# A pad behind each position's block in DRAM, and the projection's operands fetched on ScalarE's queue

## The diff under test

Each of the 16 position blocks of an image gets a pad behind it: 1184 float16 elements in `Y1` (2,368 bytes) and 13472 in `Gd` (26,944 bytes). The zeroing of the borders of `Y1` is cut into four times as many transfers, since the blocks no longer follow each other without a gap. The function `operands` moves from SyncE to ScalarE; there step t + 3 is issued at the end of the unit two units after the one in which TensorE ran step t, and the first three at the end of unit 8 of the body. The residual loads stay on SyncE, with a semaphore for each of their two buffers.

```diff
-Y1P = NG * Y1G
+Y1P = NG * Y1G + 1184
 Y1N = 16 * Y1P
 GDR = 2 * GW
+GDP = P * GDR + 13472
...
-GDN = KC * P * 32 * GW
+GDN = KC * 16 * GDP
...
-            rows = HID * 32 // 64
+            rows = HID * 2 // 4
             for par in range(RING):
                 for off, wide in ((0, 34), (1090, Y1W - 1090)):
-                    sp.dma_start(dram(a["Y1"], par * Y1N + off, [[Y1W * rows, 64], [Y1W, rows], [1, wide]]),
-                                 view(zero[:], 0, [[34, rows], [1, wide]], 64)).then_inc(zst, 16)
+                    for q in range(4):
+                        sp.dma_start(dram(a["Y1"], par * Y1N + q * rows * Y1W + off, [[Y1P, 16], [Y1W, rows], [1, wide]]),
+                                     view(zero[:], 0, [[34, rows], [1, wide]], 16)).then_inc(zst, 16)
...
-                sp.dma_start(dram(a["Gd"], (n % RING) * GDN + G // 8 * 16 * P * GDR + (G % 8 * 16 + S % 2) * GDR,
-                                  [[P * GDR, 16], [2 * GDR, 8], [1, GDR]]),
+                sp.dma_start(dram(a["Gd"], (n % RING) * GDN + G // 8 * 16 * GDP + (G % 8 * 16 + S % 2) * GDR,
+                                  [[GDP, 16], [2 * GDR, 8], [1, GDR]]),
                              gs[S % 3][:]).then_inc(g_out[S % 3], 16)
...
         @block.scalar
         def _(act):
             act.wait_ge(zpad, 3)
+
+            def operands(n, t):
+                it, k = t // KC, t % KC
+                if t == 0:
+                    for b in range(3):
+                        act.wait_ge(g_out[b], (n + 1) * (32 * NG // 3))
+                act.wait_ge(d_used[k], n * 16 + it + OPEN)
+                act.sem_inc(issued_act, 1)
+                at = position(it)
+                act.dma_start(gt[k][:], dram(a["Gd"], (n % RING) * GDN + (k * 16 + at) * GDP,
+                                            [[8 * GDR, 16], [GDR, 8], [1, GDR]])).then_inc(d_in[k], 16)
+                act.dma_start(yt[k][:], dram(a["Y1"], (n % RING) * Y1N + at * Y1P + k * 8 * Y1G + 1 + TP,
+                                            [[8 * Y1W, 16], [Y1W, 8], [1, 32 * TP]])).then_inc(d_in[k], 16)
...
+                        t = STEP_AT.get(((u - 2) // 9, (u - 2) % 9))
+                        if proj and t is not None and t + KC < STEPS:
+                            operands(n - 1, t + KC)
+                        if proj and u == 8:
+                            for t in range(KC):
+                                operands(n - 1, t)
...
             bodies(act, body)
+            for t in range(STEPS):
+                operands(N - 1, t)
```

More of the change, by code:

```diff
@@ L185, in _ @@
                                  dram(a["ws"], (32 * t + 16 * u) * 1024, [[1024, 16], [1, 1024]])).then_inc(s_in, 16)
-            sp.wait_ge(zst, 32 * RING)
+            sp.wait_ge(zst, 128 * RING)
         @block.gpsimd
@@ L628, in stage2 @@
         issued = sem("transfers_released")
+        issued_act = sem("operand_loads_released")
         x_in = sem("x_in")
@@ L657, in stage2 @@
         added = sem("projection_added")
-        r_in = sem("residual_in")
+        r_in = [sem(f"residual_in{b}") for b in range(2)]
         r_out = sem("residual_out")
@@ L779, in residual_in @@
                 sp.dma_start(res[i % 2][:].rearrange("p a b -> p (a b)"),
-                             dram(a["xs"], n * XIM + i * 16 * HW, [[XP, P], [1, 16 * HW]])).then_inc(r_in, 16)
+                             dram(a["xs"], n * XIM + i * 16 * HW, [[XP, P], [1, 16 * HW]])).then_inc(r_in[i % 2], 16)
             def residual_out(n, i):
@@ L809, in body @@
                         if proj and H == 0 and sub == 2:
-                            for t in range(KC):
-                                operands(n - 1, t)
+                            residual_in(n - 1, 0)
                         for v in range(3):
@@ L816, in body @@
                                     residual_out(n - 1, t // 12 - 1)
-                                if t + KC < STEPS:
-                                    operands(n - 1, t + KC)
+                                if (t + KC) % 12 == 0 and t + KC < STEPS:
+                                    residual_in(n - 1, (t + KC) // 12)
                     if after:
@@ L835, in _ @@
             gates_store(N - 1, 2 * NG - 1)
-            for t in range(KC):
-                operands(N - 1, t)
+            residual_in(N - 1, 0)
             for t in range(STEPS - KC):
@@ L840, in _ @@
                     residual_out(N - 1, t // 12 - 1)
-                operands(N - 1, t + KC)
+                if (t + KC) % 12 == 0:
+                    residual_in(N - 1, (t + KC) // 12)
             residual_out(N - 1, 3)
@@ L1053, in project @@
                 dve.wait_ge(d_used[KC - 1], n * 16 + it + 1 + OPEN)
-                dve.wait_ge(r_in, (n * 4 + it // 4 + 1) * 16)
+                dve.wait_ge(r_in[it // 4 % 2], (n * 2 + it // 8 + 1) * 16)
                 rows = view(res[it // 4 % 2][:], 2 * (it % 2) + it // 2 % 2, [[HW, 16], [4, 32]])
```

## The program it belongs to

```python
def _L1_conv_ref(x, w_in, fft_w, w1, w3, w5, w_out):      # HID = 192, P = 16
    x = _conv(x, w_in, 0, 1)                               # 64 -> 192 channels, 1x1
    ...                                                    # 16x16 patches
    xf = jnp.fft.rfft2(xp.astype(jnp.float32)) * fft_w     # a filter per channel
    xp = jnp.fft.irfft2(xf, s=(P, P))
    ...
    x1, x3, x5 = _conv(x, w1, 0, c), _conv(x, w3, 1, c), _conv(x, w5, 2, c)   # depthwise
    g = jax.nn.gelu(x1, approximate=False)
    return _conv(jnp.concatenate([g * x3, g * x5, x1], axis=1), w_out, 0, 1)  # projection to 64
x = x + _L0_conv_ref(_gn(x), L0_conv_gates)                # a dense 4x4 convolution
x = x + _L1_conv_ref(_gn(x), L1_conv_w_in, ...)
```

## The kernel as it stood

| What | Value |
|---|---|
| median of three runs | 9727.63 us (9713.8 to 9742.14) |
| the profiled execution: its time, its span | 9738.11 us, 9736.0 us |
| busy over the span: PE, DVE, ACT, POOL | 85%, 55%, 39%, 38% |
| 6000 to 8000 us: PE busy, ACT busy | 1724.50 us, 987.84 us |
| 6000 to 8000 us: granted TensorE clock, DMA share, GB/s | 0.94, 0.89, 244 |
| 9250 to 9736 us: PE busy, DMA share, GB/s | 381.69 us, 0.93, 295 |
| `gt<-Gd`, 768 issues of 552.0 KB | 7.2 us to landing (median) |
| `ct<-Y`, 384 issues of 576.0 KB | 9.3 us to landing (median) |

### One profiled run, no edit

The page is one execution under the profiler, slowest core; times in us unless marked ns, Lnnn a source line. Parts: engine busy times, 40 slices in busy tenths (PEclk is TensorE's granted clock), DMA queues, the critical chain, the costliest instruction groups (busy, mean ns, idle before and its releaser), DMA issues.

```text
span 9736.0 us, 193235 instructions
## 1 busy us (share of the span) xinstructions
PE 8227.6 (85%) x68304; PEld 4601.3 (47%) x68304; DVE 5355.9 (55%) x7025; ACT 3775.6 (39%) x5412; POOL 3653.5 (38%) x2637
## 2 busy tenths in 40 slices
PE   1999999997488889898888888898988888898986
PEld 1444444443355545454555555454545545454543
DVE  2222222221367666676766666676766666666762
ACT  0110111101255545444554545454544545444541
POOL 2211222111144444444444444444444444444431
PEclk6999999998699999999999999999999999999998
DMA  9366545662156988988888888988888898988998
GB/s 104 57 104 103 90 86 86 100 103 52 35 139 172 250 240 247 247 245 244 243 250 241 246 239 247 245 253 244 240 244 238 248 247 248 239 257 240 246 279 310
DMA packets 1295113, 1934.16 MB, mean 199 GB/s; under 512 B 113088, under 2 KB 900672, under 8 KB 1277696
## 3 DMA queue, kind: packets, MB, share of 16 engines
q1 hardware_dynamic: 1294208, 1922.54, 77.1%
HBM read 1141.36 MB, written 780.93 MB: 197 GB/s over the span
## 4 chain that ended last, share of the span: by engine, by line
issue 39%; POOL 25%; PE 5%; DVE 2%; DMA 2%; ACT 1%; SPq 1%; POOLq 0%; DVEq 0%; ACTq 0%
POOL gs L865 15%; POOL y L860 7%; POOL xn L854 3%; PE dw L1176 2%; DMA yt<-Y 1%; PE front L1135 1%; DVE cw L999 1%; PE pd L1195 1%; PE front L1145 0%; PE pd L1191 0%; PE mid L1161 0%; DVE f L1028 0%; SPq L740 0%; DVE g L1050 0%; PE front L1125 0%
## 5 line engine op out<-in xcount | busy, mean ns | idle before, releaser
L1176 PE MATMUL dw<-ct,cw 128*128 128x363 f16 x18432 | 3295.2, 327 | 0.0
L865 POOL TENSOR_TENSOR gs<-g,gs 128x1104 f16<-128x1104 f32 x768 | 1834.7, 2389 | 2765.8 <-ACT gs L941 2765.8
L1176 PEld LDWEIGHTS dw<-ct,cw 128*128 128x128 f16 x18432 | 1704.6, 100 | 1387.0 <-issue 508.4
L567 PE MATMUL psC<-xn,c_Wc 128*128 (+1 forms) x9216 | 2043.3, 384 | 133.1 <-DVE img L506 89.5
L1050 DVE TENSOR_TENSOR g<-dw,g 128x363 f32<-128x363 f32 x2304 | 1202.4, 530 | 789.9 <-PE dw L1176 711.9
L935 ACT ACTIVATE g<-mid,c_w1g 128x363 f32<-128x363 f32 x2304 | 1177.6, 558 | 1150.5 <-PE mid L1161 1076.8
L567 PEld LDWEIGHTS psC<-xn,c_Wc 128*128 128x128 f16 x9216 | 902.7, 98 | 1262.2 <-issue 135.1
L860 POOL TENSOR_TENSOR y<-unfolded,y 128x512 f16<-128x512 f32 x768 | 1036.1, 1372 | 1183.2 <-ACT y L929 1183.2
L941 ACT ACTIVATE gs<-g 128x1104 f16<-128x1104 f32 x768 | 860.9, 1121 | 1401.3 <-DVE g L1050 1401.1
L999 DVE TENSOR_TENSOR cw<-c_tabs,c_cmask 128x1024 f16<-128x1024 f16 x768 | 1310.4, 1706 | 0.0
L506 DVE TENSOR_TENSOR img<-psC,img 128x512 f32<-128x512 f32 x256 | 176.8, 690 | 1580.7 <-PE psC L567 1304.0
(11 more groups left out here) (98 smaller groups left out, 5564.3 us busy)
## 6 DMA issues: line engine op xcount, KB each, us to landing
Gd<-gs SPq DMA_DIRECT2D x768, 552.0 KB, 5.5
gt<-Gd SPq DMA_DIRECT2D x768, 552.0 KB, 7.2
ct<-Y SPq DMA_DIRECT2D x384, 576.0 KB, 9.3
Y<-y SPq DMA_DIRECT2D x768, 264.0 KB, 7.1
yt<-Y SPq DMA_DIRECT2D x768, 264.0 KB, 8.3
img<-in_x SPq DMA_DIRECT2D x32, 2048.0 KB, 24.5
raw<-in_x SPq DMA_DIRECT2D x64, 1024.0 KB, 18.1
xs<-img SPq DMA_DIRECT2D x128, 512.0 KB, 9.8
```

What stands on the lines that cost most here:

```text
L567: last = nc.tensor.matmul(psC[:, p, :], a["Wc"][:, wi, si * 4 + kw, :], view(xn[b][:], di * (RP + 2) * FR_W + (c * 4 + si) * FR_W + kw, [[ ...
L865: nc.gpsimd.tensor_tensor(gs[S % 3][:, 1], g[S % 2][:], gs[S % 3][:, 0], ALU.subtract).then_inc(glo, 1)
L1176: last = nc.tensor.matmul(dw[:, b, 0:NB], cw[S % 3][:, wi, q, :], view(ct[G % 3][:], s * Y1W + b * NB + (q // 2) * TP + q % 2, [[1, NB]]), ...
```

## A guess before measuring

TensorE was taken as busiest, the DMA engines nearly as full, so only DMA waits idling TensorE counted. 9728 - 175 (later stalls) + 45 (ScalarE issues) = about 9600 us; predicted 9595 us, range 9390 to 9750.

## Timing with the edit

Faster: a run takes 2.2% less time than it did.

The changed kernel takes 9508.99 us (median of four, 9501.82 to 9533.17) against 9725.83 us for the kernel before, measured beside it: 0.9779 of the time, 95% interval 0.9767 to 0.9791, so about 217 us faster.

What follows compares the result with a forecast made beforehand.

Steps and rivals of the forecast that it cites:

- Faster, since the fetch stalls lie on TensorE's path: Whole kernel: fetch waits count where TensorE stands idle, 77.8 us in 5000 to 6500 us; faster by over 0.3%, chance 0.66.
- The first stall stays: Projection start of each image: 10.9 us stall kept, first three fetches still asked for only about a unit before.
- All later stalls fall away: Later projection fetches of an image: stalls of 8.0 and 3.7 us vanish, about 11.7 us an image, 175 us over fifteen.
- The later stalls blamed on SyncE's standing on GpSimd's low halves: SyncE's queue: stood 484.0 us on GpSimd's low halves, with fetches behind those stores, giving the two later stalls.
- 45 us lost to 96 more issues an image on ScalarE: ScalarE's queue: added issues cost 32 us and more; waits absorb most, 3 us an image lost, 45 us.
- Nothing for the pads: Pads: no conflict seen in the landing times, no gain counted, range leaning down for them.
- The end, taken as unchanged: Last projection, after the last image's gates: DMA at 0.93 busy, keeps its time.

## Looking back

### Why the prediction was right, and where it was off

The time is 217 us shorter because the operand fetches of the projection no longer stand behind the stores of `y` on SyncE's queue. A group of eight such stores took 10.5 to 11.5 us to issue in the kernel before, and a fetch that followed it in program order came that much later, while TensorE stood still. In the loop (from the first to the last copy `gs<-g`) TensorE's waits on the fetches fell from 359.2 to 118.2 us, 241 us, and the loop became 246 us shorter. With all transfers left on SyncE's queue and four of the six store groups put behind the fetches, these waits fell by 224 us and the kernel took 9542.8 us, against 9723 us of the kernel before beside it.

- **Faster, since the fetch stalls lie on TensorE's path: right.** The forecast was 9595 us with a range of 9390 to 9750; measured were 9509 us. The direction and the path held, the terms did not. The forecast took 175 us off for the later stalls of an image (11.7 us each) and nothing for the first, and added 45 us for ScalarE. In the loop the later stalls gave 119.5 us, the first ones 121.5 us, and TensorE's busy time, which had no term, 47 us. That 9509 still fell inside the range owes something to luck: its lower part was held open for the pads, which gave nothing.
- **"The first stall stays": wrong, and the largest part of the miss.** It was argued that the first fetches of an image are still asked for only about a unit before they are wanted. Added up from TensorE's timeline, the stalls at the first step of the fifteen projections in the loop fell from 194.6 to 73.1 us, from 13.0 to 4.9 us each. What held the first fetch was the eight stores ahead of it (11.26 us of issue at the place looked at), which ScalarE's queue does not have in front of it; ScalarE issued it 3.5 us before SyncE had finished those stores.
- **All later stalls fall away: half right.** The stall of about 8 us an image, whose fetch came right behind another group of eight stores, is gone. One of about 3 us near the end of an image's projection is left, where 3.7 us had been counted as gain.
- **The later stalls blamed on SyncE's standing on GpSimd's low halves: wrong reason.** That wait was 484.0 us in 1500 before. With four store groups put behind the fetches it is still 453.8 us, and the stalls are nearly as small as in the changed kernel; in the changed kernel it grew to 822.7 us while the stalls shrank. The harm came from the time in which the queue was busy issuing.
- **45 us lost to 96 more issues an image on ScalarE: about that size.** TensorE's wait in the front for `unfolded`, which VectorE makes from a tile that ScalarE copies, grew by 58 us in the loop: 226.5 us before, 284.8 in the changed kernel and 272.7 in it without the pads. In the three runs that left the fetches on SyncE it was 223.5 to 230.1 us, so the growth came with the move. ScalarE's copies `gs<-g` now stood 62.3 us behind issues, up to 6.1 us at the six issues that open an image's projection, and 59.8 us on the landing of earlier stores `Gd<-gs`; neither wait was on ScalarE's list before. That these holds are what TensorE waits for in the front is likely, but was not traced step by step.
- **Nothing for the pads: right.** With the move and no pads the kernel took 9505.0 us, with the pads and no move 9745.1 us (1.0015 of before). The Trainium skill's page "DMA: Bandwidth & Descriptors", in "Latency and other measured facts", has transfers slow down at row pitches of large powers of two and recover with a few KiB of padding. The block pitches here were 552 and 864 KiB, not powers of two, and the runs agree that there was nothing to recover: of the transfers that step from block to block, `ct<-Y` lands in 9.3 us with the pads and 8.9 without, `Gd<-gs` in 5.4 and 5.1.
- **The start was left out of the sum.** The zeroing of `Y1`'s borders in 32 transfers instead of 8 keeps SyncE's queue until 105.8 us instead of 81.0; the weight's way through DRAM comes behind it (`Wo<-ws` at 114.1 us, before 95.6), and the first layer's first store comes 17.3 us later. With this zeroing and no pads the delay is the same, so the zeroing costs about 17 us of the gain.
- **The end, taken as unchanged: right.** From the last `gs<-g` to the end it was 159.7 us before and 156.4 us after.

The same page of the Trainium skill says, in "Issuing engines are not separate DMA queues", that transfers from several engines share the same 16 DMA engines, and that issuing on more than one saves only the time "to initiate the DMA, which is usually small relative to the DMA itself". The first half fits: putting the stores later on the one queue gained 180 us without a second one. The second holds for a single store of `y`, which took 1.28 us (median) to issue and 7.1 us to land, but not for the group: eight in a row held the queue for 10.5 us and more, longer than one of them took to land.

### What to carry to other kernels

When an engine stalls on a load, look in the issuing engine's timeline at what was issued just before it: a group of stores can hold the queue longer than the load itself takes to land (here 10.5 us and more against 8.1). Put loads that are waited for ahead of stores that have slack, or on a queue of their own, and look at what then stands behind the moved stores. With all six groups moved, the load of the next image's input stood behind two of them; TensorE's new wait of 155 us ate most of the 214 us that its waits on the fetches had fallen, and the kernel took 9687.5 us. A long total of a queue's waits on semaphores did not by itself show that the queue was in the way.

### What the runs showed that was not expected

The DMA engines' busy share of 0.89 was not the limit that it looked like. In 4000 to 9000 us it is 0.89 both before and after, while the bytes moved rise from 245 to 254 GB/s; with four store groups put behind the fetches on SyncE's queue it is 0.91 at 253 GB/s. These are the windows of before, of after and of that run (PE, PEld, DVE, ACT, POOL busy; granted clock, DMA share, GB/s):

```profile
4000.00:9000.00 5000.00, 4324.41 (x41730) 2572.52 (x41726) 3350.20 (x4084) 2492.39 (x3732) 2282.11 (x1276) 0.94 0.89 245
```

```profile
4000.00:9000.00 5000.00, 4459.52 (x43482) 2660.01 (x43480) 3476.75 (x4252) 2584.06 (x3875) 2400.96 (x1324) 0.96 0.89 254
```

```profile
4000.00:9000.00 5000.00, 4454.23 (x43159) 2661.46 (x43156) 3491.00 (x4223) 2571.74 (x3853) 2377.36 (x1315) 0.95 0.91 253
```

The gain is not waits alone. In the loop TensorE's mean granted clock rose from 0.94 to 0.96 of full speed (a mean over its two levels, 2.4 and 1.2 GHz), with TensorE less often idle, and its busy time for the same matmuls fell by 47 us; the depthwise matmul's mean went from 327 to 325 ns, which is 27 us over 18,432 of them. That the clock makes all of the 47 us was not shown. The time to issue one store of `y` on SyncE differs widely for one shape, from 0.60 to 2.36 us in 5000 to 6500 us before, with a median of 1.28 us, and up to 4.71 us after the change.
